# Row maxima between the chunk products of groups 2 and 3, and ten more of them ahead of the first scores

### Which function is being tuned?

```python
x = x + linear_attention(layernorm(x))
x = x + ffn(layernorm(x))
# attention b, per batch entry: 16 heads of 16
q, k, v = (h @ w + b for w, b in (wq, wk, wv))     # h = layernorm(x)
q, k = apply_rope(q), apply_rope(k)
scores = where(causal, q @ k.T / 4, -inf)
x = x + softmax(scores) @ v @ wo + bo
x = x + ffn(layernorm(x))
```

### What was edited?

Sixteen maxima instead of six stand in `SECOND`, ahead of the first scores, and the list beside the steps is shorter by ten. In the stretch of chunk products the maxima are issued in other places: between the two halves of a transposition, between the two matmuls of a chunk of keys, and in pairs between chunks. The transpose of the first block's row maxima comes two maxima later. ScalarE takes group 2's high part before group 3's queries, and GpSimd's sines and rotation of group 3 come two steps sooner.

```diff
@@ -115,8 +115,8 @@
 
     early = tiles_of(0, 0) + tiles_of(1, 0) + tiles_of(2, 0)
     first = tiles_of(0, 1)
-    second = tiles_of(1, 1)[:6]
-    late = tiles_of(1, 1)[6:] + tiles_of(2, 1) + tiles_of(3, 0) + tiles_of(3, 1) + [
+    second = tiles_of(3, 0) + tiles_of(1, 1) + tiles_of(2, 1)[:4]
+    late = tiles_of(2, 1)[4:] + tiles_of(3, 1) + [
         t for t in tiles_of(0, 2) + tiles_of(1, 2)[:8] + tiles_of(0, 3) + tiles_of(1, 2)[8:] + tiles_of(1, 3)] + [
         t for u in (2, 3) for j in (2, 3) for t in tiles_of(u, j)]
     at = [[] for _ in STEPS]
@@ -124,7 +124,7 @@
 
     room = np.cumsum([0] + [QB - step_offset(s) + ROOM for s in range(len(STEPS))])
     ends = MAXIMA_END[1:]
-    due = [1 + max(i for i, t in enumerate(late) if block_of(t) <= n) for n in range(1, len(BLOCKS))]
+    due = [1 + max([-1] + [i for i, t in enumerate(late) if block_of(t) <= n]) for n in range(1, len(BLOCKS))]
     step = given = 0
     while given < len(late):
         _, end, goal = max(((d - given) / (room[e] - room[step]), e, d) for e, d in zip(ends, due) if e > step)
@@ -147,7 +147,7 @@
 
 
 EARLY, FIRST, SECOND, BESIDE = maxima_plan()
-MAX_ORDER = EARLY + FIRST + [("rows", 0)] + SECOND + [t for tiles in BESIDE for t in tiles] + [("back", len(BLOCKS) - 1)]
+MAX_ORDER = EARLY + FIRST + SECOND[:2] + [("rows", 0)] + SECOND[2:] + [t for tiles in BESIDE for t in tiles] + [("back", len(BLOCKS) - 1)]
 BESIDE_FROM = len(EARLY) + len(FIRST) + 1 + len(SECOND)
 MAX_INDEX = {t: m for m, t in enumerate(MAX_ORDER)}
 BLOCK_MAXIMA = [1 + max(m for t, m in MAX_INDEX.items() if t[0] == "max" and block_of(t) == n) for n in range(len(BLOCKS))]
@@ -456,10 +456,10 @@
             if s == FIRST_STEP[UNITS]:
                 pool.wait_ge(own_in, 16 * (GT + 1))
                 pool.tensor_tensor(xo, xo, wo_bias.unsqueeze(1).to_broadcast([P, GROUPS, D]), ALU.add).then_inc(own_bias, 1)
-            if s == 2:
+            if s == 0:
                 sines(3)
-            if s in (4, 6):
-                rotated(3, slice(s // 2 - 2, s // 2 - 1))
+            if s in (2, 4):
+                rotated(3, slice(s // 2 - 1, s // 2))
             if s == 8:
                 rest(3)
             if s == 10:
@@ -617,8 +617,8 @@
         values(2)
         act.activation(sd[:, CLOSE, 1:2], eps[:, :], ACT.Exp).then_inc(table_ok, 1)
         keys(3)
+        high(2)
         queries(3)
-        high(2)
         act.wait_ge(mx_done, MAX_INDEX["rows", 0] + 1)
         for h in range(2):
             act.dma_start(qst[KROWS:SROWS, h, 0:QB], m_row[:, 0, h * OT:(h + 1) * OT]).then_inc(m_first, 16)
@@ -883,9 +883,9 @@
         for item in FIRST:
             bank_of_maxima(item)
         block_maxima(0)
-        bank_of_maxima(("rows", 0))
         for item in SECOND[:2]:
             bank_of_maxima(item)
+        bank_of_maxima(("rows", 0))
         swapped(3)
         for item in SECOND[2:]:
             bank_of_maxima(item)
@@ -937,8 +937,11 @@
                                         tile_of(2 * half + t)[:, c * P:(c + 1) * P], ident[:, :])
             return last
 
-        def turn(ln, g, tile_of):
+        def turn(ln, g, tile_of, between=()):
             for half in range(2):
+                if half == 1:
+                    for item in between:
+                        bank_of_maxima(item)
                 i = TR[ln, g] + half
                 if i >= 2:
                     pe.wait_ge(tr_sb, i - 1)
@@ -990,8 +993,8 @@
             pe.wait_ge(tr_sb, TR[2, g] + 2)
             residual("f", g, xT2[:, g % 2, :, :], weff)
 
-        def turn_third(g):
-            turn(3, g, lambda j: xn3[:, j, :])
+        def turn_third(g, between=()):
+            turn(3, g, lambda j: xn3[:, j, :], between)
 
         def keys_queries_values(g, items=range(KQ_ITEMS), between=()):
 
@@ -1004,6 +1007,9 @@
                     pe.wait_ge(kq_used, i - 1)
                 if n < 2:
                     for c in range(KC):
+                        if c == 1:
+                            for item in between:
+                                bank_of_maxima(item)
                         last = pe.matmul(ps[:, bank, :], wk[:, c, n * P:(n + 1) * P], xt[:, c, :],
                                          start=(c == 0), stop=(c == KC - 1))
                 elif n == 2:
@@ -1193,27 +1199,26 @@
         pe.wait_ge(hide_ok, 1)
         for item in EARLY[:2]:
             bank_of_maxima(item)
-        keys_queries_values(2, (3,))
-        for item in EARLY[2:4]:
-            bank_of_maxima(item)
-        turn_third(3)
-        for item in EARLY[4:6]:
-            bank_of_maxima(item)
+        keys_queries_values(2, (3,), EARLY[2:3])
+        bank_of_maxima(EARLY[3])
+        turn_third(3, EARLY[4:6])
         keys_queries_values(2, (4,), EARLY[6:8])
         for item in EARLY[8:10]:
             bank_of_maxima(item)
-        for n in range(3):
-            keys_queries_values(3, (n,))
-            if n == 0:
-                for item in EARLY[10:]:
-                    bank_of_maxima(item)
-            for item in FIRST[0:4] if n == 0 else FIRST[2 + 2 * n:4 + 2 * n]:
-                bank_of_maxima(item)
-        keys_queries_values(3, (3,), [("rows", 0)] + SECOND[:2])
-        for item in SECOND[2:4]:
+        keys_queries_values(3, (0,), EARLY[10:12])
+        for item in FIRST[:2]:
             bank_of_maxima(item)
-        keys_queries_values(3, (4,))
-        for item in SECOND[4:]:
+        keys_queries_values(3, (1,), FIRST[2:4])
+        for item in FIRST[4:6]:
+            bank_of_maxima(item)
+        keys_queries_values(3, (2,))
+        for item in FIRST[6:]:
+            bank_of_maxima(item)
+        keys_queries_values(3, (3,), SECOND[:2] + [("rows", 0)])
+        for item in SECOND[2:5]:
+            bank_of_maxima(item)
+        keys_queries_values(3, (4,), SECOND[5:8])
+        for item in SECOND[8:]:
             bank_of_maxima(item)
         pe.wait_ge(x2_ok, TILES)
         pe.wait_ge(ones_in, 16)
```

### What does the profiler show before the change?

How to read it: one execution, slowest core, us unless ns; L and a number is a source line. 1 busy time by engine, 2 the same in 40 slices (tenths; PEclk the granted TensorE clock), 3 DMA queues, 4 the chain that set the end, 5 groups by cost and what they waited for, 6 DMA issues and landing times.

```text
span 254.9 us, 6641 instructions; the slowest of 8 cores (253.2 to 254.9 us)
## 1 busy us (share of the span) xinstructions
PE 233.1 (91%) x2573; PEld 156.0 (61%) x2573; DVE 168.9 (66%) x434; ACT 133.4 (52%) x219; POOL 79.0 (31%) x104
## 2 busy tenths in 40 slices
PE   0899999999899999888898989999999999899985
PEld 0798488888758586434454545665555555566553
DVE  1651240788717999756899799979889879232235
ACT  2685130032583566633636443676676675458750
POOL 4002000000015184983999632471221212112210
PEclk9999999999999999999999799999999999999999
DMA  6999970000000625801732532300000000000002
GB/s 155 264 335 271 293 284 13 21 0 3 1 0 0 182 78 134 227 3 39 191 85 69 146 105 20 89 3 3 3 3 3 3 3 3 1 3 1 4 3 82
DMA packets 21121, 19.89 MB, mean 78 GB/s; under 512 B 8034, under 2 KB 20066, under 8 KB 20962
## 3 DMA queue, kind: packets, MB, share of 16 engines
q1 hardware_dynamic: 21054, 19.45, 27.3%
q10 hardware_dynamic: 36, 0.00, 0.0%
HBM read 10.37 MB, written 0.52 MB: 43 GB/s over the span
## 4 chain that ended last, share of the span: by engine, by line
PE 57%; DVE 16%; POOL 10%; issue 8%; ACT 5%; DMA 2%; SPq 1%; POOLq 0%; DVEq 0%; ACTq 0%
PE ps L954 11%; PE ps L1090 10%; PE ps L1106 9%; PE ps L1034 7%; PE ps L1116 5%; DVE pm L783 5%; PE ps L936 3%; PE ps L1169 3%; PE ps L1130 3%; POOL region_p L424 2%; POOL region_p L405 2%; POOL region_p L415 2%; POOL hml L434 2%; DMA x<-in_x 2%; ACT hml L533 2%
## 5 line engine op out<-in xcount | busy, mean ns | idle before, releaser
L652 ACT ACTIVATE region_p<-ps 128x1024 f32<-128x1024 f32 (+3 forms) x96 | 69.2, 772 | 43.9 <-PE ps L1090 43.8
L783 DVE TENSOR_REDUCE pm<-ps 128x1 f32<-128x512 f32 (+3 forms) x128 | 76.2, 634 | 13.7 <-PE ps L1034 8.3
L1034 PE MATMUL ps<-region_k,qst 96*32 96x512 bf16 (+3 forms) x640 | 49.2, 355 | 5.7 <-DVE pm L783 4.2
L452 POOL TENSOR_TENSOR region_p<-region_p,seen 128x128 int32<-128x128 int32 x64 | 28.6, 457 | 74.7 <-ACT region_p L652 74.7
L1106 PE MATMUL ps<-region_p,vu 128*17 128x256 f32 (+7 forms) x768 | 39.0, 322 | 0.5 <-ACT region_p L652 0.4
L1090 PE MATMUL ps<-qst,region_k 98*128 98x256 bf16 (+7 forms) x384 | 38.9, 244 | 0.6 <-ACT region_p L652 0.4
L1090 PEld LDWEIGHTS ps<-qst,region_k 98*128 98x128 bf16 x384 | 30.0, 98 | 12.6 <-ACT region_p L652 4.9
L1106 PEld LDWEIGHTS ps<-region_p,vu 128*17 128x17 f32 x768 | 20.1, 97 | 16.6 <-ACT region_p L652 1.8
L1034 PEld LDWEIGHTS ps<-region_k,qst 96*32 96x32 bf16 x640 | 14.2, 95 | 23.7 <-DVE pm L783 11.8
L405 POOL TENSOR_TENSOR region_p<-region_p,region_r 128x1024 f32<-128x1024 f32 x4 | 9.5, 2370 | 43.8 <-ACT region_p L517 43.8
L954 PE MATMUL ps<-wqkvo,region_t 128*128 128x256 f32 x80 | 20.2, 391 | 0.5 <-DVE region_t L808 0.4
(11 more groups left out here) (129 smaller groups left out, 286.8 us busy)
## 6 DMA issues: line engine op xcount, KB each, us to landing
region_k<-hml SPq DMA_DIRECT2D x24, 256.0 KB, 3.2
region_r<-in_rope SPq DMA_DIRECT2D x1, 2048.0 KB, 15.5
x<-in_x SPq DMA_DIRECT2D x3, 512.0 KB, 9.7
qst<-hml SPq DMA_DIRECT2D x24, 64.0 KB, 2.8
region_k<-in_wvT_a SPq DMA_DIRECT2D x1, 1024.0 KB, 14.9
region_k<-in_wkT_a SPq DMA_DIRECT2D x1, 1024.0 KB, 16.5
region_k<-in_woT_a SPq DMA_DIRECT2D x1, 1024.0 KB, 19.7
region_k<-in_wq_a SPq DMA_DIRECT2D x4, 256.0 KB, 8.8
```

The source lines that it names most:

```text
L452: pool.tensor_tensor(tile, tile, seen[:, :].unsqueeze(1).to_broadcast([P, HG, OT]), ALU.mult).then_inc(hid_ok, 1)
L652: act.activation(prob[:, s % SLOTS_P, :, off:], ps[:, bank:bank + 2, :].rearrange("p b (h t) -> p (b h) t", t=QB)[:, :, off:], ACT.Exp, sc ...
L783: dve.tensor_reduce(to, bank[:, 0:keys], AX.X, ALU.max).then_inc(mx_done, 1)
L1034: last = pe.matmul(ps[h * COLS:(h + 1) * COLS, bank, 0:keys], qst[0:KROWS, u * HG + h, (j * GT + a) * OT:(j * GT + a + 1) * OT], kst[0:KRO ...
```

### What were the times without the change?

| what | before |
|---|---|
| time, median of 3 runs | 257.64 us (255.98 to 257.67) |
| the profiled execution: time, span of its slowest core | 256.83 us, 254.9 us |
| TensorE (PE) busy | 233.1 us, 91% of the span |
| VectorE (DVE) busy | 168.9 us, 66% |
| ScalarE (ACT) busy | 133.4 us, 52% |
| GpSimd (POOL) busy | 79.0 us, 31% |
| row maxima, TensorE (L1034) | 640 matmuls, 49.2 us |
| row maxima, VectorE (L783 and L780) | 76.2 us and 15.7 us |
| first scores (L1090) begin | 124.30 us |

### What was predicted before the run?

TensorE was taken to bound the kernel, VectorE close behind. Savings of 0.9, 0.8, 1.4 and 0.7 us less 1.2 us gave 2.6 us, from 257.6 to about 255.1 us, range 252.4 to 258.2 us.

### What happened to the run time?

Run time went up by 2.2%.

The kernel became slower: 262.7 us against 257.65 us, a ratio of 1.022 (95% interval 1.0195 to 1.0246). The profiled execution took 261.95 us, the span of its slowest core is 260.0 us.

What follows compares the result with a forecast made beforehand.

Steps and rivals of the forecast that it cites:

- the earlier high part: Group 2's high part taken earlier on ScalarE: about 1.5 us of slack for GpSimd's group 3 work, no time by itself.
- The clock: TensorE's granted clock, 0.70 from 140 to 145 us, a loss of 1.5 us; even chance of return, counted 0.7 us.
- The waits that were summed: TensorE's waits: 0.9 us saved between chunk products, 0.8 at the row transpose, 1.4 in attention steps; 1.2 comes back.
- the waits for reductions: In the attention steps, maxima fall from 58 to 48 in the first 24; 1.4 us of waits counted as gone.
- the two at the row transpose: Two TensorE waits of 0.4 us around the row transpose; two tiles put ahead hide most of the 0.8 us.
- The run of eight: Eight tiles in one run on two banks ahead of the first scores; about 1.2 us of waiting comes back.
- the sum: Forecast saving over the kernel: 0.9 + 0.8 + 1.4 + 0.7 - 1.2 = 2.6 us.
- The strongest way to the other side: Attention steps paced by GpSimd's masking and its chain, first scores some 5 us later: about 260 us; slower, chance 0.10.

### Why was the prediction wrong?

The prediction was 255.1 us with a range of 252.4 to 258.2 us; the measured time is 262.7 us, and in the other direction.

- **The main cause.** Ten maxima fewer in the attention steps made the steps faster than the chain of work that they hide. The keys and queries of group 3 are split into bf16 parts on ScalarE and GpSimd from step 8 on and carried by DMA, about 15 us in all, and TensorE first reads them in step 16. TensorE came to that product 13.8 us after the split began in the kernel before (on the five cores with the full clock) and 12.0 us after the change, so that it stood still for 2.5 to 4.1 us on every core, where those five had waited 0.67 to 2.14 us. Behind the longer wait all eight cores ran at half clock, 1.2 GHz, for some 6 us; before, none of the five had lost the clock there. With group 3's split two steps sooner and its parts ahead of other transfers in the queue, the ratio to the kernel before fell from 1.022 to 1.007, and that wait and that dip were gone from all cores; with the ten maxima put back beside the steps and the rest of the change kept it was 0.997, and with the ten moved in the kernel before and nothing else changed it was 1.033.
- **The step that failed** is the overlap of group 3's split with the attention steps: the prediction put the wait for it at nothing, in the sentence that the earlier high part gives GpSimd's work on group 3 some slack "and no time by itself". That wait measured 2.5 to 4.1 us. The sentence went by group 2's high part and never held group 3's chain against the steps in front of its reader. The chain is tied to step 8, not to group 2. Its margin could be read from the profile of before: on two of the eight cores TensorE already waited 2.14 and 1.16 us for these rows. The rows shown for the prediction are of the slowest core, which ran at half clock just before that product, came to it at 15.4 us instead of 13.8, and so waited only 0.17 us.
- **The clock** was to come back, at an even chance of 1.5 us. The dip of before did go, on the slowest core, but two new ones came. Behind the wait for group 3 the clock was 0.50 from 155 to 160 us. Ahead of it, four of eight cores fell to 0.50 around 130 us, after a stretch in which TensorE was busy for about 4 of every 5 us; these cores are 2.0 us longer than the others (259.6 against 257.6 us). Why these four is open: core 6, which fell, was busy 3.71, 4.04 and 4.16 us of the three stretches of 5 us from 115 to 130 us, and core 0, which kept 1.00, 3.57, 4.17 and 3.86 us. With 14 extra transposes in those gaps all eight cores kept the clock at 1.00, but the ratio was still 1.019: the wait for group 3 rose to 4.74 us on the slowest core, where the group's rows took 16.8 us from the start of the split instead of 14.7.
- **The waits that were summed** were partly right in size, but their sum was not. In the attention steps, from 128 to 172 us, the waits for reductions fell from 2.4 to 1.1 us in the mean of eight cores, against 1.4 us forecast (0.4 of the 2.4 us stood at group 3's first product), and the two at the row transpose fell from 0.8 to 0.2 us. The run of eight gave back 0.58, 0.28, 0.20 and 0.30 us, 1.4 us in all against 1.2 us forecast. Missed was a wait of 1.27 us ahead of the scores: the fifth of the sixteen stood behind VectorE's shuffle of group 3 (1.64 us), which the change had not moved. So from 104 to 170 us the waits for reductions are 3.9 us in the mean of the cores, against 4.0 before, where the sum had 1.1 us less. (The sum itself gives 255.0 us from 257.6 and 2.6; 255.1 was written.)
- **The strongest way to the other side** was named as 260 us, by GpSimd's masking pacing the steps. The time was near, the mechanism was not: after the change TensorE did not wait for a mask between 104 and 170 us.

By the Trainium skill, page "TensorE: Matmul & The Clock Gate", section "HAM oscillation — how this bites in real kernels", waits for DMA between bursts of matmuls make TensorE fall back to its lower clock, so that the next burst starts at that clock. This trace agrees: 2.77 us of standing still, then a clock of 0.50 from 155 to 160 us. The same page of the Trainium skill says under "What's actually happening" that the clock follows how busy TensorE has just been; the stretch with the extra transposes, busy 4.82 instead of 4.16 us and at 1.00 instead of 0.73, fits that, while core 0 of the changed kernel, busy only 3.86 us of the same stretch and at 1.00, shows that the busy time of a stretch alone does not tell which core falls.

What stays open is the rest. With group 3 sooner the kernel is still 0.7% slower than before, although the ten maxima left the steps. Two of its cores keep the dip around 130 us, all have new waits, some 0.7 us for a mask and 0.5 us for an exponential, and five wait 0.2 to 1.0 us for block 2's row maxima, which the edit itself brought. How much of the 0.7% is any of these was not measured, nor what the reordering of the queue is worth without the earlier split.

### What carries over to other kernels?

Work that is moved out of a stretch makes the stretch shorter, and whatever was hidden behind it needs that length: before thinning a stage, follow each chain that starts in it to its reader and compare the two durations, on every core and not only on the slowest. If the margin is near zero, move the chain first. And a wait on TensorE costs more than its length where the clock falls behind it: here about 3 us of waiting came with about 6 us at half clock, an estimated loss of 3 us more.

### What did the runs show that was not expected?

- Cores that run the same program part ways at the clock. With the change, four of eight lost it around 130 us for 6 to 10 us and four did not, at nearly the same busy time of TensorE ahead of it; with only the ten maxima moved all eight did, and with the gaps filled by extra transposes none.
- A dip can hide a wait. Cores 0, 1 and 7 of the kernel before ran at half clock from 142 to 145 us, and their first product of group 3 waited 0.17 us. The five cores that kept the clock waited 0.67 to 2.14 us there, which the profile puts down to the DMA on cores 5 and 6 and to a reduction on cores 2, 3 and 4.
